# Writing PSUM columns side by side for the right operand of a projection, and reading them channel by channel

### What does this kernel compute?

```python
def _L1_conv_ref(pair, Wa, ba, Wb, bb):
    left = jnp.einsum('bikd,ed->bike', pair, Wa) + ba
    right = jnp.einsum('bkjd,ed->bkje', pair, Wb) + bb
    upd = jnp.einsum('bikd,bkjd->bijd', left, right)
    return pair + upd

x = x + _L0_conv_ref(_gn(x), ...)
x = x + _L1_conv_ref(_gn(x), Wa, ba, Wb, bb)
```

### What does the change do?

The right batches used to write the result of row v of a batch into PSUM columns 4c + v, channel c, so that a later read went through the bank in the order in which the stage tile wants it. Now they write columns 128v + c, like the left batches, and ScalarE and VectorE read the right banks in the order channel, row: neighbouring elements of their read lie 128 columns apart. The bias of the right operand no longer needs a copy in the old order, and the VectorE copy that made it is gone.

```diff
--- before.py
+++ after.py
@@ -1189,9 +1189,6 @@
                                             ALU.subtract))
                     for u in range(1, QT):
                         chain(dve.tensor_copy(p.kap1[:, q, u * C:(u + 1) * C], p.kap1[:, q, 0:C]))
-                chain(dve.tensor_copy(p.kap1[:, 2, :].rearrange("p (c i) -> p i c", i=QT),
-                                      p.kap1[:, 1, :].rearrange("p (i c) -> p i c", i=QT)))
-
                 for q in range(2):
                     chain(dve.tensor_scalar(diag[:, q, :], p.ident[:, :], p.st1[:, q:q + 1], None, ALU.mult))
                 dve.sem_inc(operand, 1)
@@ -1256,10 +1253,6 @@
         def first_group(q):
             return q if isinstance(q, int) and q == 0 else (2 * q - 1) * G
 
-        def spread(n):
-
-            return bank[n % 8][:, :, :].rearrange("p i c -> p (i c)").rearrange("p (c i) -> p i c", i=QT)
-
         def half_of(s, right, half, m):
             tile = stage[s % SR][:, :, :]
             if not right:
@@ -1267,9 +1260,8 @@
             return tile.rearrange("p h (q c i) -> p h q c i", q=2, c=CH)[:, :, half, :, m * QT:(m + 1) * QT]
 
         def bank_of(n, right):
-            if not right:
-                return bank[n % 8][:, :, :].rearrange("p i (h c) -> p i h c", c=CH)
-            return spread(n).rearrange("p i (h c) -> p h c i", c=CH)
+            order = "p i (h c) -> p h c i" if right else "p i (h c) -> p i h c"
+            return bank[n % 8][:, :, :].rearrange(order, c=CH)
 
         with nc.Block() as block:
             @block.sync
@@ -1315,14 +1307,15 @@
                                 pe.wait_ge(x_lo, q * U + (u + 1))
                             pe.wait_ge(v_lo, first_batch(q) + (n + 1))
                             pe.matmul(bank[n % 8][:, :, :].rearrange("p i c -> p (i c)"), lhsT=p.half_ones[:, :],
-                                      rhs=p.kap1[:, 2 * int(r), :], start=True, stop=False)
+                                      rhs=p.kap1[:, int(r), :], start=True, stop=False)
                             for v in range(QT):
                                 if r:
                                     t = g * IB + m * QT + v
-                                    hi, lo, dst = yth[1 - k][:, t, :], ytl[1 - k][:, t, :], spread(n)[:, v, :]
+                                    hi, lo = yth[1 - k][:, t, :], ytl[1 - k][:, t, :]
                                 else:
                                     t = (m % 2) * QT + v
-                                    hi, lo, dst = yh[u % YR][:, t, :], yl[u % YR][:, t, :], bank[n % 8][:, v, :]
+                                    hi, lo = yh[u % YR][:, t, :], yl[u % YR][:, t, :]
+                                dst = bank[n % 8][:, v, :]
                                 pe.matmul(dst, lhsT=hi, rhs=wh[:, :], start=False, stop=False)
                                 pe.matmul(dst, lhsT=hi, rhs=wl[:, :], start=False, stop=False)
                                 last = pe.matmul(dst, lhsT=lo, rhs=wh[:, :], start=False, stop=(v == QT - 1))
@@ -1459,7 +1452,7 @@
         p.lah, p.lal, p.lbh, p.lbl = (sb(n, [C, C], F16) for n in ("lah", "lal", "lbh", "lbl"))
         p.st1 = sb("st1", [C, 2], F32)
         p.res_st = sb("res_st", [128, 2, C], F32)
-        p.kap1 = sb("kap1", [C, 3, QT * C], F16)
+        p.kap1 = sb("kap1", [C, 2, QT * C], F16)
         p.half_ones = sb("half_ones", [C, C], F16)
 
         with ExitStack() as early:
```

### What did one profiled run look like?

How to read it: one execution, slowest core, us unless ns; L and a number is a source line. 1 busy time by engine, 2 the same in 40 slices (tenths; PEclk the granted TensorE clock), 3 DMA queues, 4 the chain that set the end, 5 groups by cost and what they waited for, 6 DMA issues and landing times. The chain is left out here.

```text
span 4384.1 us, 77814 instructions
## 1 busy us (share of the span) xinstructions
PE 3750.8 (86%) x26789; PEld 2915.8 (67%) x26789; DVE 2803.3 (64%) x4010; ACT 2597.9 (59%) x3593; POOL 2412.5 (55%) x1223
## 2 busy tenths in 40 slices
PE   6995999999996999994777777579999996788787
PEld 3555888888885888882222222368888885676676
DVE  7985777777774323236999999878878862222222
ACT  6874777777774555554777787555666641222222
POOL 1114666666663555554888888699998940000000
PEclk9997999999998999997999999889999998899899
DMA  7765889898896999994888888599999989999998
GB/s 248 275 230 193 292 298 314 288 316 296 286 319 225 381 392 390 398 370 187 304 303 301 303 301 302 174 259 302 303 307 303 307 237 395 404 406 404 406 404 335
DMA packets 1106100, 1365.97 MB, mean 312 GB/s; under 512 B 25754, under 2 KB 964052, under 8 KB 1099828
## 3 DMA queue, kind: packets, MB, share of 16 engines
q1 hardware_dynamic: 1105972, 1364.25, 88.7%
HBM read 833.59 MB, written 530.55 MB: 311 GB/s over the span
## 5 line engine op out<-in xcount | busy, mean ns | idle before, releaser
L802 PE MATMUL mix_bank<-mix_pb,mix_pa 128*128 128x384 f16 x2304 | 767.6, 333 | 218.2 <-DMA mix_pa<-a_parts 217.3
L803 PE MATMUL mix_bank<-mix_pb,mix_pa 128*128 128x384 f16 x2304 | 765.6, 332 | 0.0
L804 PE MATMUL mix_bank<-mix_pb,mix_pa 128*128 128x384 f16 x2304 | 764.4, 332 | 0.0
L633 PE MATMUL zset<-const_rows,pj_rt 128*128 128x256 f16 x2304 | 628.7, 273 | 44.8 <-POOL pj_yl L612 44.8
L635 PE MATMUL zset<-wh,pj_yh 128*128 128x256 f16 x2304 | 628.6, 273 | 0.0
L637 PE MATMUL zset<-wh,pj_yl 128*128 128x256 f16 x2304 | 628.6, 273 | 0.0
L636 PE MATMUL zset<-wl,pj_yh 128*128 128x256 f16 x2304 | 628.6, 273 | 0.0
L687 DVE SCALAR_TENSOR_TENSOR zset<-zset,pj_sig 128x512 f32<-128x512 f32 x576 | 401.8, 699 | 267.8 <-ACT pj_sig L659 267.8
L891 DVE SCALAR_TENSOR_TENSOR mix_o<-mix_bank,mix_res 128x384 f32<-128x384 f32 x384 | 206.4, 555 | 563.4 <-PE mix_bank L804 403.7
L802 PEld LDWEIGHTS mix_bank<-mix_pb,mix_pa 128*128 128x128 f16 x2304 | 332.0, 144 | 281.5 <-issue 233.3
L876 ACT ACTIVATE mix_res<-mix_res,mix_st 128x1152 f32<-128x1152 f32 x128 | 173.1, 1352 | 577.5 <-DMA mix_res<-x 577.5
(11 more groups left out here) (226 smaller groups left out, 9767.0 us busy)
## 6 DMA issues: line engine op xcount, KB each, us to landing
mix_pb<-b_parts SPq DMA_DIRECT2D x128, 1152.0 KB, 10.8
mix_pa<-a_parts SPq DMA_DIRECT2D x128, 1152.0 KB, 13.0
x_rows<-in_x SPq DMA_DIRECT2D x24, 3072.0 KB, 14.0
r_rows<-r_full SPq DMA_DIRECT2D x24, 3072.0 KB, 18.4
a_parts<-pj_stage_a SPq DMA_DIRECT2D x72, 1024.0 KB, 5.0
b_parts<-pj_stage_b SPq DMA_DIRECT2D x72, 1024.0 KB, 8.0
ab_sum<-mix_o SPq DMA_DIRECT2D x128, 576.0 KB, 9.7
join_x<-in_x SPq DMA_DIRECT2D x96, 768.0 KB
```

Of the source, the lines that this page charges most:

```text
L633: pe.matmul(dst, lhsT=rt[k][:, t0 // QT, kt * 128:(kt + 1) * 128], rhs=p.const_rows[:, u, w], start=True, stop=False)
L802: pe.matmul(dst, lhsT=a_hi, rhs=b_hi, start=(kt == 0), stop=False)
L803: pe.matmul(dst, lhsT=a_hi, rhs=b_lo, start=False, stop=False)
L804: last = pe.matmul(dst, lhsT=a_lo, rhs=b_hi, start=False, stop=(kt == KT - 1))
```

### How fast was the old version?

| | us |
|---|---|
| median of 3 runs | 4387.75 |
| lowest, highest | 4383.96, 4388.45 |
| the profiled execution, its own time | 4385.91 |
| span of the profiled execution | 4384.1 |
| busy TensorE matmuls / VectorE / ScalarE / GpSimd | 3750.8 / 2803.3 / 2597.9 / 2412.5 |

### What happened to the run time?

Change in run time: -0.48%.

| | before | after |
|---|---|---|
| median, us | 4387.75 (5 runs, 4383.81 to 4393.46) | 4367.87 (5 runs, 4360.1 to 4369.94) |
| ratio | | 0.9952, interval 0.994 to 0.9963 |
| span of the profiled execution, us | 4384.1 | 4363.1 |

What follows compares the result with a forecast made beforehand. The prediction took TensorE, near its limit, and GpSimd, nearly as full, to bound the second projection; 22 to 31, 15 to 18 and about 1 us made some 42 us, so 4346 us, between 4325 and 4374 us.

Steps and rivals of the forecast that it cites:

- The terms of the sum: Second projection: 22 to 31 us from GpSimd's wait in the squares, 15 to 18 us last stretch, about 1 us vector copy.
- A right batch will fall from 1.53 us to the 0.93 us of a left one: TensorE, second projection: each right batch saves 0.60 us, 288 x 0.60 = 173 us of work, little of it reaching the end.
- Stepped reads by ScalarE and VectorE will cost what plain ones do: Right banks of the second projection: reads with a step of 128 columns expected at about today's 0.68 us.
- The way to a slower kernel: Squares: stepped PSUM reads double VectorE's 0.68 us, adding 21 us to its 62 us; about 4420 us; slower 0.06.
- GpSimd will be the limit of the squares: Eight squares, about 81 us each: TensorE then needs 60, GpSimd still 78 us; 22 to 31 of 31.4 us wait falls away.
- That condition: Second projection: if transfers can't exceed 304 GB/s (78 us squares need about 320), only the last stretch gains; about 4370 us.
- The last stretch will give 15 to 18 us: End of second projection, 32 right batches alone: 32 x 0.60 = 19 us, 15 to 18 counted as ScalarE, VectorE, stores follow closely.
- The vector copy taken out will give 1 us: Ahead of the second projection: taking out one vector copy gives about 1 us.

### Why was the prediction right in direction and twice too large in size?

The prediction was 4346 us, 42 us faster, in a range from 4325 to 4374 us. The measured 4367.87 us lie in the range; the measured gain, 20 us, is half of the forecast one. (The terms of the sum, 22 to 31, 15 to 18 and 1 us, make anything from 38 to 50 us; 42 is a choice among them.)

**Main cause of the measured outcome.** The gain is made in the last stretch of the second projection, which has right batches alone. There TensorE sets the pace, each right batch costs it less, and the stretch fell from 56.6 to 33.5 us. With the new order (side-by-side writes, stepped reads) in this last body alone the kernel took 4368.07 us against 4388.77 us, ratio 0.9951, the same gain as that of the whole change (0.9952). In the eight squares before it, where seven eighths of the right batches lie, loads and stores set the pace: TensorE's busy time fell by 124 us, the time by 7.6 us.

**A right batch will fall from 1.53 us to the 0.93 us of a left one: right.** It fell to 0.89 us. The Trainium skill, SBUF — State Buffer, in the section "Door 1: The DMA port swizzle", says that non-contiguous PSUM access patterns slow matmuls significantly, since PSUM has short lines of two float32 values. The traces agree: with writes four columns apart a 128-column matmul came every 0.11 us, with writes side by side every 0.055 us; in the last stretch, at a granted clock of 1.00, so 2.4 GHz, in both kernels, a batch took 56.6 / 36 = 1.57 us and 33.5 / 36 = 0.93 us with its share of the end.

**Stepped reads by ScalarE and VectorE will cost what plain ones do: right.** 677 ns after, 679 ns before. The way to a slower kernel that hung on them did not come about. Its price, 4420 us, does not follow from its figures: 62 + 21 = 83 us of VectorE's work in squares of 81 us make some 13 us over eight squares, not 32. The 62 us were those of one window of 79 us; over the eight squares VectorE was busy for 539 / 8 = 67 us each, with which the price would have been about 8 x (67 + 21 - 81) = 56 us, an estimate from these rows.

**GpSimd will be the limit of the squares, 78 us each, so 22 to 31 us of its wait for TensorE fall away: wrong, and this is the step that failed.** The eight squares gave 7.6 us in the traces. I took GpSimd's 16 x 4.87 us as what remains once TensorE is quick, and put the transfers aside as a condition. The window of the eight squares moves 196 to 198 MB, and in every run with full traffic it did so at 303 to 308 GB/s and took 640 to 652 us, 80 to 81.5 us a square, whatever the engines did:

| eight squares, us | old order | new order |
|---|---|---|
| as they are | 651.3 | 643.7 |
| one of GpSimd's two turning copies left out | 650.1 | 652.0 |
| the same, with eight load buffers | | 646.5 |
| half of the store traffic left out | | 612.9 |
| both left out | 613.8 | 471.0 |

Read down the columns, the table gives each limit by itself: transfers 640 to 652 us, GpSimd 613 us (busy 609, waits for VectorE included), TensorE in the old order 614 us (busy 608), and in the new order TensorE and VectorE 471 us. The change lowered a limit that was already under the highest one. Where both other limits are gone, it is worth 142.8 us. The two windows of 643.7 and 639.7 us (the new order in the squares alone) lie some 7 us under those of 651.3 and 646.4 us in the old order (the second with the new order in the last body alone), and a part of that seems real: with the new order in the squares alone the kernel ran at 0.9981 of the time before, interval 0.997 to 0.9992, 9 us in all, 3 of them in the last stretch. Yet the whole change took no less time than the new order in the last body alone (4367.87 and 4368.07 us), so the size of this part is not shown. That it is GpSimd's shorter wait for TensorE is likely (31.4 and 30.2 us in the two kernels with the old order in the squares, 12.6 and 19.2 us in the two with the new one), but no run takes this wait away by itself.

The prediction did name this outcome: if the transfers can't go faster, only the last stretch gains, and the time is about 4370 us. That condition held, and 4367.87 us came of it. The fault was to name this case and to forecast from the other one. The row for it was there: a DMA share of 1.06 at 304 GB/s in the steady part, against 0.86 at 222 GB/s in the first square.

**The last stretch will give 15 to 18 us: the mechanism right, the size by luck.** It gave 23.1 us inside the stretch, since there are 36 right batches behind the last left one and each saved (56.6 - 33.5) / 36 = 0.64 us. I had counted 32 at 0.60 us, 19 us, and taken off 1 to 4 us for the engines and stores behind them. Then 4.5 us were given back: the stores had kept up with slow batches (DMA share 0.67) and did not with quick ones (1.03), so the next stage's first load was issued 10.0 us behind the last VectorE operation instead of 5.5 us. The net, 18.6 us, is near the forecast, because two misses cancel: the stretch gave 4 us more than 19, and what followed took as much back.

**The vector copy taken out will give 1 us: not shown.** The start of the stage scatters by 5 us.

### What carries over to other kernels?

Before pricing a saving on one engine, write down for the same stretch the limit of each of the others, with the bytes of the stretch over the rate of its steady rows among them; a saving is worth only what it takes off the highest limit, and only down to the next one. Where the DMA share stands at the highest value of the stage in just the stretch in question, price the transfers as the limit and forecast from there, rather than name them as a condition. The stretches at the ends of a pipeline, where only one side runs, can hold the whole gain: price them by themselves, with their exact number of batches, and look at what must drain behind them.

### What did the runs show of the hardware?

- With float32 results four columns apart a float16 matmul of 128 columns costs 0.11 us of TensorE instead of 0.055 us at a granted clock of 1.00, while ScalarE and VectorE read the same bank with a step of 128 columns at the same cost as before (598 and 677 ns for 512 elements a partition, against 597 and 679 ns).
- GpSimd and VectorE slow each other. VectorE's split of 1,024 elements has a median of 1.29 us in the kernel with one turning copy and lighter stores and of 2.36 us in the kernel after; a turning copy of GpSimd takes either about 1.95 or about 3.0 us. The Trainium skill, SBUF — State Buffer, in the section "SBUF: two separate sides", has GpSimd and a VectorE operation with two inputs in SBUF, as this split is, take a shared pair of ports by an exclusive lock that is held for a whole instruction. The traces agree: in the timeline of the kernel after below (start, us), the operation that begins first keeps its short time, and the one that begins while it runs takes about as much longer as the first still needs.

```profile
3072.81 1.28 DVE L1384 SCALAR_TENSOR_TENSOR sq_yl<-sq_x,st,sq_yh 128x1024 f16<-128x1024 f32 x1 [0.35 <-ACT sq_yh L1354]
...
3072.93 3.04 POOL L1332 COPY sq_yth<-sq_yh 128x1024 f16<-128x1024 f16 x1 [2.50 <-ACT sq_yh L1354]
...
3075.92 1.98 POOL L1335 COPY sq_ytl<-sq_yl 128x1024 f16<-128x1024 f16 x1
...
3076.40 2.58 DVE L1384 SCALAR_TENSOR_TENSOR sq_yl<-sq_x,st,sq_yh 128x1024 f16<-128x1024 f32 x1
```

- TensorE's granted clock in the squares fell from 0.99 to 0.94 of 2.4 GHz. That it waited more does not explain this by itself: with one turning copy left out it was busy for 473 of 652 us, less than in the kernel after (495 of 644), and its clock was 0.99. One place where the clock fell shows a single long wait ahead of it: in the kernel after TensorE's matmuls stopped at about 3061.5 us and went on at 3067.8 us, where a bias matmul took 0.60 us instead of 0.38, and from 3065 to 3070 us the granted clock was 0.50 (1.2 GHz); from 3073 us on it was 1.00. Why the clock fell elsewhere stays open. Between the two kernels with both cuts (one turning copy, half of the store traffic), which both ran at a clock of 1.00, its busy time differs by 607.8 - 453.9 = 154 us; with full traffic, at 0.99 and 0.94, it fell by only 124 us. The slower clock is the likely reason for the 30 us between; that they cost no time, as the transfers set the pace, is argued and not tested.
- Full-traffic squares ran at 303 to 308 GB/s with packets of 512 bytes, the product behind them, whose packets are larger (263.5 MB in 133,950 packets from 3650 to 4300 us of the kernel after), at 405 GB/s. No run here changed the size of the packets, so that they are the cause is not shown.
